# Attention and FFN units on 64x64 tiles from group 57 on, with upper and lower halves apart and three PSUM banks in a ring

## The chip, the cores and the metric

The kernel runs on the 8 cores of one Trainium2 chip. Every core has the same program and one of the 8 batch items, and no core talks to another. The time is the device time of the slowest core in microseconds, a median over runs. A core has TensorE (matrix products into the accumulator memory PSUM, eight banks of 128 partitions by 512 floats), VectorE and ScalarE (elementwise work, both read PSUM), GpSimd and SyncE (here only issuers of DMAs). In the profile these are PE, DVE, ACT, POOL and SP; PEld is the loading of TensorE's stationary operand.

## The reference

For each batch item, x is 2048 x 1024:

```
xn = layernorm(x)
q, k, v = xn Wq.T, xn Wk.T, xn Wv.T          # 16 heads of 64
attn = softmax((q k.T / 8) * mask)           # mask: 1 inside a "palace", sigmoid(w) outside
s = attn v
g = silu(relu(xn quant(W1).T + b1) quant(W2).T + b2)     # 1024 -> 4096 -> 1024
out = x + s * g
quant(W) = clip(round(W / (mean|W| + 1e-5)), -1, 1)
```

## The kernel before

Rows of x are permuted so that the mask becomes blocks. Layernorm, transposition and V for half of the heads come first. Then attention runs over 32 item pairs `itp` (8 pairs of heads x 4 blocks of 512 queries), each over 16 chunks of 128 keys. Two chunks are a *group*; there are 256 groups, numbered from 0.

TensorE's order is written out by hand in `tensor_program`. In each group: `scores` (L456: four matmuls on tiles of 64 rows x 128 columns, one head in the upper rows, the other in the lower), `pv` of the group before (L472: the product with V on strips of 128 rows x 32 columns, four strips beside each other), now and then `den` (L490: the denominators, a product with ones, on the same strips), and one *unit* (`unit`, L342 in `eight`): 8 x 4 matmuls on 128x32 strips that make a 128x512 block of K, of Q, or of one of the two FFN layers F1 and F2. So FFN work fills the groups while ScalarE exponentiates. Units that have no group left run after attention, in the *tail*, as plain 128x128 matmuls (L338).

PSUM: banks 0 to 3 hold scores (two chunks), bank 4 the numerators, bank 5 the denominators, and units alternate between banks 6 and 7:

```python
BANK = [6 + i % 2 if i < NATT else (i - NATT) % 8 for i in range(len(UNITS))]
```

ScalarE exponentiates each chunk (L560), and once per item pair takes the logarithm of the denominators and exponentiates its negative (L565, L571). VectorE copies units out of PSUM (`out_of_psum`), copies the numerators (`numerators`, L707), multiplies (`attended`), and quantises FFN weights (`quantise`, L697 and L702) behind every fourth FFN unit. For the first seven item pairs the denominators are summed by TensorE from the raw exponentials; from group 56 on VectorE adds exponentials pairwise (`tile_sum`, L713) and again (`four_sum`, L718), and TensorE sums the rest. Before a unit TensorE waits until the unit that had the bank before it has been copied out. The quantisation thresholds come from two units called THR, in group 23 and group 56. SyncE loads FFN weights in the order of `STAGE`; GpSimd loads the next Q and K weights when the units that used the last ones are done.

Of the kernel before, what the change touches and what calls it, by code (L numbers as in the profile page):

```python
# [25 lines left out]
ARENA = 206816  # L26
# [3 lines left out]
TR = 6  # L30
NRAW = 7
QR = 4
# [14 lines left out]
THR_SLOT = (23, 56)  # L47
# [3 lines left out]
def build_slots():  # L51
    slot = [None] * NGR
    for i in range(1, NITP):
        slot[8 * i - 3] = ("Q", i)
    for hp in range(1, HP):
        for ts, back in enumerate((16, 13, 10, 7)):
            slot[32 * hp - back] = ("K", hp, ts)
    for k in range(2):
        assert slot[THR_SLOT[k]] is None
        slot[THR_SLOT[k]] = ("THR", k)  # L60
    free = [g for g in range(NGR) if slot[g] is None]
    vs = [("V", tc) for tc in range(KC)]
    fs = list(FFN)
    for g in free:
        if vs:
            slot[g] = vs.pop(0)
        elif g >= FFN_FROM:
            slot[g] = fs.pop(0)
    return slot, fs


SLOT, TAIL = build_slots()
UNITS = PRE + [u for u in SLOT if u is not None] + TAIL
NPRE = len(PRE)
NATT = len(UNITS) - len(TAIL)
U_OF = {u: i for i, u in enumerate(UNITS)}
LASTF2 = [("F2", NQ - 1, dc, ts) for dc in range(DC) for ts in range(TS)]

BANK = [6 + i % 2 if i < NATT else (i - NATT) % 8 for i in range(len(UNITS))]

# [23 lines left out]
for _g in range(NGR + 1):  # L104
# [8 lines left out]
for _u in TAIL:  # L113
    if quant_after(F_OF[_u]) is not None:
        STAGE.append(("qz", quant_after(F_OF[_u])))
# [8 lines left out]
def build_nc():  # L124
# [35 lines left out]
    tt = [at(o + 2048 * i, 1024, BF16) for i in range(TR)]  # L160
    o += 2048 * TR
# [54 lines left out]
    ones32 = at(o, 32, BF16)  # L216
    o += 64
# [5 lines left out]
    def bank(i):  # L223
        return PS[:, 512 * i:512 * (i + 1)]
# [5 lines left out]
    def t_at(g):  # L230

        return g - 8 * NRAW + 1


    DEN = [("raw", g) for g in range(8 * NRAW)] + [("sum", g) for g in range(8 * NRAW, NGR, 4)]
    DEN_AT = {}
    for n, (kind, g) in enumerate(DEN):
        DEN_AT.setdefault(g + 2 if kind == "raw" else g + 5, []).append(n)
    DEN_OF = {g: n + 1 for n, (kind, g) in enumerate(DEN)}

    def den_end(itp):

        return DEN_OF[8 * itp + (7 if itp < NRAW else 4)]

# [15 lines left out]
    p_tr, p_v, p_u, p_s, p_pv, p_d = sem("p_tr"), sem("p_v"), sem("p_u"), sem("p_s"), sem("p_pv"), sem("p_d")  # L260

# [71 lines left out]
    def tensor_program(e):  # L333
# [13 lines left out]
        def unit(u):  # L347
            i = U_OF[u]
            out = bank(BANK[i])
            strips = NPRE <= i < NATT  # L350
# [80 lines left out]
        def scores(g):  # L431
            itp, j = g // 8, g % 8
            hp, qs = itp // TS, itp % TS
            if g == 0:
                e.wait_ge(a_xn, KC)
                e.wait_ge(a_v, KC)
            if j == 0:
                wait_out_of_psum(e, [("Q", itp)])
            if j % 2 == 0 and qs == 0:
                wait_out_of_psum(e, [("K", hp, j // 2)])  # L440
            q0, q1 = 256, 768
            step = None
            if j // 2 == qs:
                q0, step = (0, 512) if j % 2 == 0 else (256, 512)
            for kc in (2 * j, 2 * j + 1):
                gi = itp * KC + kc
                b = 2 * (kc % 2)
                if gi >= 2:
                    e.wait_ge(a_exp, gi - 1)
                for hh in range(2):  # L450
                    rows = slice(64 * hh, 64 * hh + 64)
                    if step is None:
                        rhs = qb[itp % 2][rows, q0:q1]
                    else:
                        rhs = qb[itp % 2].rearrange("p (b s c) -> p b s c", b=2, s=2)[rows, :, q0 // 256, :]
                    mm = e.matmul(bank(b + hh), kb[hp % 2][rows, kc * 128:(kc + 1) * 128], rhs,  # L456
                                  start=True, stop=True, tile_position=(64 * hh, 0))
                mm.then_inc(p_s, 1)

        def pv(g):  # L460
            itp, j = g // 8, g % 8
            hp = itp // TS
            if j == 0 and itp >= 1:
                e.wait_ge(v_n, itp)
            if g == HP // 2 * TS * 8:
                wait_out_of_psum(e, [("V", tc) for tc in range(KC)])
            for kc in (2 * j, 2 * j + 1):
                gi = itp * KC + kc
                e.wait_ge(a_exp, gi + 1)
                for q in range(4):  # L470
                    col = 128 * (hp * KC + kc) + 32 * q
                    mm = e.matmul(bank(4)[32 * q:32 * q + 32, :], vt[:, col:col + 32],  # L472
                                  pt[gi % PR][:, 512 * (q // 2):512 * (q // 2) + 512],
                                  start=(kc == 0), stop=(kc == KC - 1), tile_position=(0, 32 * q))
                mm.then_inc(p_pv, 1)

        def den(n):
            kind, g = DEN[n]
            itp = g // 8
            first = g % 8 == 0  # L480
            last = g % 8 == (7 if kind == "raw" else 4)
            if first and itp >= 1:
                e.wait_ge(v_d, itp)
            if kind == "raw":
                two = [pt[(2 * g) % PR], pt[(2 * g + 1) % PR]]
            else:
                two = [tt[g % TR], tt[(g + 2) % TR]]
                e.wait_ge(v_f, (g - 8 * NRAW) // 2 + 2)
            for q in range(4):
                mm = e.matmul(bank(5)[32 * q:32 * q + 32, :], ones32[:],  # L490
                              two[q // 2][:, 512 * (q % 2):512 * (q % 2) + 512],
                              start=first, stop=last, tile_position=(0, 32 * q))
            mm.then_inc(p_d, 1)

        e.wait_ge(v_c, 3)
        for g in range(NGR):
            scores(g)
            if g >= 1:
                pv(g - 1)
            for n in DEN_AT.get(g, []):  # L500
                den(n)
            if SLOT[g] is not None:
                unit(SLOT[g])
        pv(NGR - 1)
        for n, u in enumerate(TAIL):
            if n == 0:
                e.wait_ge(a_exp, NITP * KC)
            if n == 1:
                den(len(DEN) - 1)
            if n == 4:  # L510
                e.wait_ge(v_n, NITP)
            if n == 5:
                e.wait_ge(v_d, NITP)
            unit(u)


    def scalar_program(e):
# [32 lines left out]
        def exps(gi):  # L550
            b = 1024 * (gi % 2)
            e.wait_ge(p_s, gi + 1)
            if gi >= PR:
                e.wait_ge(p_pv, gi - PR + 1)
                old = (gi - PR) // 2
                if old < 8 * NRAW:
                    e.wait_ge(p_d, DEN_OF[old])
                else:
                    e.wait_ge(v_t, t_at(old))
# [3 lines left out]
        def ln_den(itp):  # L563
# [3 lines left out]
        def recip(itp, hh):  # L567
# [6 lines left out]
        for g in range(NGR):  # L574
            exps(2 * g)
            exps(2 * g + 1)
            if g >= 8 and g % 8 == 2:
                ln_den(g // 8 - 1)
            if g >= 8 and g % 8 in (3, 4):
                recip(g // 8 - 1, g % 8 - 3)  # L580
        ln_den(NITP - 1)
        recip(NITP - 1, 0)
        recip(NITP - 1, 1)
# [30 lines left out]
    def vector_program(e):  # L614
        e.memset(epsT[:], 1e-5).then_inc(v_c, 1)
        e.memset(ones32[:], 1.0).then_inc(v_c, 1)
# [92 lines left out]
        def tile_sum(g):  # L709
            e.wait_ge(a_exp, 2 * g + 2)  # L710
            if g - TR >= 8 * NRAW:
                e.wait_ge(p_d, DEN_OF[(g - TR) // 4 * 4])
            e.tensor_tensor(out=tt[g % TR][:], in0=pt[(2 * g) % PR][:], in1=pt[(2 * g + 1) % PR][:],  # L713
                            op=ALU.add).then_inc(v_t, 1)

        def four_sum(g):
            e.wait_ge(v_t, t_at(g + 1))
            e.tensor_tensor(out=tt[g % TR][:], in0=tt[g % TR][:], in1=tt[(g + 1) % TR][:],  # L718
                            op=ALU.add).then_inc(v_f, 1)

        def denominators(itp):
            e.wait_ge(p_d, den_end(itp))
# [6 lines left out]
        def attended(itp):  # L729
            hp, qs = itp // TS, itp % TS  # L730
            e.wait_ge(a_rc, 2 * itp + 2)
            for hh in range(2):
                e.tensor_copy(out=rcp[64 * hh + 32:64 * hh + 64, :],
                              in_=rcp[64 * hh:64 * hh + 32, :]).then_inc(v_rc, 1)
            e.wait_ge(v_rc, 2 * itp + 2)
# [36 lines left out]
        for g in range(NGR + 1):  # L772
# [3 lines left out]
            if g >= 8 and g % 8 == 0:  # L776
                numerators(g // 8 - 1)
            if g > 8 * NRAW:
                tile_sum(g - 1)
# [4 lines left out]
            if g >= 8 * NRAW + 2 and g % 2 == 0:  # L784
                four_sum(g - 2)
# [6 lines left out]
            if done in F_OF and quant_after(F_OF[done]) is not None:  # L792
                quantise(quant_after(F_OF[done]))
        for n, u in enumerate(TAIL):
            if n == 2:
                denominators(NITP - 1)
# [63 lines left out]
```

## Time and profile before

| | |
|---|---|
| median of 3 runs | 971.28 us (969.71 to 991.17) |
| span of the profiled execution, slowest core | 967.3 us |
| spans of the 8 cores | 965.1 to 967.3 us |
| PE busy | 930.9 us (96%), 12524 matmuls |
| DVE busy | 758.8 us (78%) |
| ACT busy | 627.5 us (65%) |
| from group 55 to the first tail unit | 235.44 to 816.83 us |

The span runs from the first to the last instruction of the core; the profiled execution has no time of its own beside it, and the median of the runs is 4.0 us longer than its span. A matmul's end is modelled, so a row of several matmuls includes the draining of the last one.

### The profile page before, as it was taken

How to read it: one execution, taken by the hardware profiler on the slowest of the kernel's cores; microseconds unless marked ns; L12 is line 12 of the kernel's file. 1: busy time of each engine (PE TensorE's matmuls, PEld its weight loads, DVE VectorE, ACT ScalarE, POOL GpSimd, SP SyncE). 2: the span in 40 equal slices, each digit the busy share in tenths (PEclk: the TensorE clock that was granted, in tenths of full speed). 3: DMA queues.
4: the chain of work that ended last, by engine and by line, in shares of the span. 5: the costliest groups of instructions: out<-in, count | busy, mean ns of one | idle time of the engine just before them, and what ended most of it. 6: DMA issues, size and time to landing. Idle time of an engine off the chain costs nothing.

```text
span 967.3 us, 32593 instructions; the slowest of 8 cores (965.1 to 967.3 us)
## 1 busy us (share of the span) xinstructions
PE 930.9 (96%) x12524; PEld 380.1 (39%) x12524; DVE 758.8 (78%) x1095; ACT 627.5 (65%) x739; POOL 27.4 (3%) x54
## 2 busy tenths in 40 slices
PE   2899999999999999999999999999999999999997
PEld 1443333333333333333333333333333333444443
DVE  3858879997788888888888888888788888732568
ACT  2566776777777777777777777777777775033322
POOL 0000000000000000000000000000000000100500
PEclk9999999999999999999999999999999999999999
DMA  8588696663110111121112110201110111631785
GB/s 211 145 228 258 238 297 207 228 222 113 35 45 26 44 47 46 45 46 45 28 43 46 46 46 25 62 30 46 35 46 25 45 46 46 170 114 66 207 286 183
DMA packets 30710, 100.71 MB, mean 104 GB/s; under 512 B 3680, under 2 KB 3680, under 8 KB 30304
## 3 DMA queue, kind: packets, MB, share of 16 engines
q1 hardware_dynamic: 20800, 75.56, 24.7%
q0 software_dynamic: 5152, 14.68, 7.4%
q10 hardware_dynamic: 4608, 8.39, 2.4%
q8 instruction: 104, 1.70, 0.7%
q14 instruction: 46, 0.38, 0.2%
HBM read 96.52 MB, written 8.39 MB: 108 GB/s over the span
## 4 chain that ended last, share of the span: by engine, by line
PE 86%; DVE 5%; DMA 4%; issue 3%; ACT 1%; DVEq 0%; SPq 0%; ACTq 0%
PE PS L342 41%; PE PS L472 14%; PE PS L456 13%; PE PS L338 11%; PE PS L371 3%; PE PS L490 2%; DMA arena<-xP 2%; DMA outT<-arena 2%; PE PS L413 2%; DVE arena L747 1%; ACT arena L560 1%; PE PS L404 1%; DVE arena L718 1%; DVE arena L683 0%; DVE arena L707 0%
## 5 line engine op out<-in xcount | busy, mean ns | idle before, releaser
L560 ACT ACTIVATE arena<-PS 128x1024 bf16<-128x1024 f32 x512 | 496.0, 1021 | 195.5 <-PE PS L456 195.5
L342 PE MATMUL PS<-arena 128*32 128x512 bf16 x7552 | 448.6, 379 | 1.1 <-DVE arena L667 1.1
L342 PEld LDWEIGHTS PS<-arena 128*32 128x32 bf16 x7552 | 203.2, 97 | 204.1 <-issue 1.8
L456 PE MATMUL PS<-arena 64*128 64x512 bf16 x1024 | 155.7, 381 | 2.8 <-ACT arena L560 2.6
L472 PE MATMUL PS<-arena 128*32 128x512 bf16 x2048 | 157.6, 384 | 0.3 <-DVE arena L707 0.3
L338 PE MATMUL PS<-arena 128*128 128x512 bf16 x672 | 151.2, 379 | 0.0
L713 DVE TENSOR_TENSOR arena<-arena 128x1024 bf16<-128x1024 bf16 x200 | 136.3, 681 | 0.4 <-ACT arena L560 0.4
L702 DVE SCALAR_TENSOR_TENSOR arena<-arena 128x1024 bf16<-128x1024 f32 x64 | 82.2, 1284 | 34.4 <-PE PS L338 24.8
L338 PEld LDWEIGHTS PS<-arena 128*128 128x128 bf16 x672 | 65.6, 98 | 79.3 <-issue 0.7
L667 DVE TENSOR_SCALAR arena<-PS,arena 128x512 bf16<-128x512 f32 x96 | 71.5, 746 | 17.6 <-PE PS L342 16.8
L718 DVE TENSOR_TENSOR arena<-arena 128x1024 bf16<-128x1024 bf16 x100 | 69.0, 690 | 7.8
L472 PEld LDWEIGHTS PS<-arena 128*32 128x32 bf16 x2048 | 31.6, 94 | 107.7 <-issue 107.3
L456 PEld LDWEIGHTS PS<-arena 64*128 64x128 bf16 x1024 | 29.9, 94 | 112.0 <-issue 111.6
L683 DVE TENSOR_REDUCE arena<-arena 128x1 f32<-128x2048 f32 x32 | 72.8, 2275 | 0.0
L596 ACT ACTIVATE arena<-PS,arena 128x512 bf16<-128x512 f32 x32 | 22.0, 687 | 51.9 <-PE PS L338 51.9
L679 DVE TENSOR_TENSOR arena<-arena,PS 128x512 bf16<-128x512 bf16 x64 | 43.6, 683 | 14.9 <-PE PS L342 10.1
L652 DVE TENSOR_SCALAR arena<-PS,arena 128x512 bf16<-128x512 f32 x32 | 24.0, 749 | 36.7 <-PE PS L342 36.1
L697 DVE TENSOR_SCALAR arena<-arena 128x1024 bf16<-128x1024 f32 x64 | 47.9, 748 | 0.8
L490 PE MATMUL PS<-arena 128*32 128x512 bf16 x424 | 41.4, 380 | 5.1 <-DVE arena L718 4.5
L605 ACT ACTIVATE arena<-PS 128x512 bf16<-128x512 f32 x32 | 19.1, 597 | 40.7 <-DVE arena L747 23.2
L571 ACT ACTIVATE arena<-arena 32x512 bf16<-32x512 f32 x64 | 39.7, 621 | 1.0
L413 PE MATMUL PS<-arena 128*128 128x512 bf16 x128 | 32.0, 396 | 4.7 <-DMA arena<-wvb 4.7
(51 smaller groups left out, 447.3 us busy)
## 6 DMA issues: line engine op xcount, KB each, us to landing
arena<-w1b SPq DMA_DIRECT2D x16, 1024.0 KB, 7.2
arena<-w1b SPq DMA_DIRECT2D x32, 512.0 KB, 3.7
arena<-w2b SPq DMA_DIRECT2D x16, 1024.0 KB, 7.4
arena<-w2b SPq DMA_DIRECT2D x32, 512.0 KB, 3.5
arena<-xP SPq DMA_DIRECT2D x16, 512.0 KB, 4.9
arena<-xT POOLq DMA_DIRECT2D x32, 256.0 KB, 10.0
outT<-arena ACTq DMA_DIRECT2D x32, 256.0 KB, 4.1
arena<-wvb POOLq DMA_DIRECT2D x2, 1024.0 KB, 14.8
```

Of the source, the lines that this page charges most:

```text
L338: mm = e.matmul(out, stationary[:, c * 128:(c + 1) * 128], moving[c], start=(first and c == 0), stop=(c == 7))
L342: mm = e.matmul(out[32 * q:32 * q + 32, :], stationary[:, c * 128 + 32 * q:c * 128 + 32 * q + 32], moving[c], start=(first and c == 0), st ...
L413: mm = e.matmul(bank(2 + tc % 2), xn[:, c * T + tc * 128:c * T + (tc + 1) * 128], wv[0][:, c * 512:(c + 1) * 512], start=(c == 0), stop=(c ...
L456: mm = e.matmul(bank(b + hh), kb[hp % 2][rows, kc * 128:(kc + 1) * 128], rhs, start=True, stop=True, tile_position=(64 * hh, 0))
L472: mm = e.matmul(bank(4)[32 * q:32 * q + 32, :], vt[:, col:col + 32], pt[gi % PR][:, 512 * (q // 2):512 * (q // 2) + 512], start=(kc == 0), ...
L490: mm = e.matmul(bank(5)[32 * q:32 * q + 32, :], ones32[:], two[q // 2][:, 512 * (q % 2):512 * (q % 2) + 512], start=first, stop=last, tile ...
L560: e.activation(out=pt[gi % PR][:], in_=PS[:, b:b + 1024], func=AF.Exp, scale=0.125, bias=-4.0).then_inc(a_exp, 1)
L667: e.tensor_scalar(out=h[:, fc * T + ts * 512:fc * T + (ts + 1) * 512], in0=src, scalar1=b1r[:, qi * FCQ + fc:qi * FCQ + fc + 1], scalar2=0 ...
L683: e.tensor_reduce(out=gred[:, i:i + 1], in_=gam[i % GR][:], axis=AX.X, op=ALU.add, apply_absolute_value=True).then_inc(v_gam, 1)
L702: e.scalar_tensor_tensor(out=wz[n % QR][:], in0=stg[n % SR][:], scalar=thr[k][:, 0:1], in1=lt[:], op0=ALU.is_gt, op1=ALU.subtract).then_in ...
L713: e.tensor_tensor(out=tt[g % TR][:], in0=pt[(2 * g) % PR][:], in1=pt[(2 * g + 1) % PR][:], op=ALU.add).then_inc(v_t, 1)
L718: e.tensor_tensor(out=tt[g % TR][:], in0=tt[g % TR][:], in1=tt[(g + 1) % TR][:], op=ALU.add).then_inc(v_f, 1)
```

## The change

From group 56 on (the 57th) every matmul of the attention stage is on a 64x64 tile: 64 rows of the contraction, 64 columns of output. What contracts over 128 rows is cut into an upper and a lower half that accumulate into the same bank. A unit is eight *shares* (c = 0 to 7); the lower half of a share is issued `LAG` = 10 shares behind its upper half, and waits on a semaphore (`p_uu`) that the unit's upper half raised. In the product with V the lower halves come some slots behind, with waits on `p_up`. Groups become pairs of steps t (key chunks) of twelve slots; slot 0 and 6 are scores. Units and denominators take turns on banks 6, 7 and 5 in a ring; an entry waits for what had its bank three entries ahead. A unit takes two steps of the ring, a denominator one, so units start at even steps until a denominator and at odd steps until the next. The denominators of an item pair become one entry, on ones of 64 columns, from four sums of four tiles; ScalarE takes the logarithm right out of PSUM, for all 128 partitions, and one exponential follows, so that VectorE's copies and additions for them go away. The second THR unit moves to group 55. Twelve units move from the ring to the tail (91 instead of 79). The first 56 groups keep their shapes.

The diff, cut to its core:

```diff
+G0 = 8 * NRAW
+T0 = 2 * G0
+NSTEP = NITP * KC
+LAG = 10
-THR_SLOT = (23, 56)
+THR_SLOT = (23, 55)
...
+    dens = [(16 * (i + 1) + 4, ("DEN", i)) for i in range(NRAW, NITP - 1)]
+    later.sort()
+    while t < NSTEP:
+        if dens and t >= dens[0][0]:
+            ring.append((t, dens.pop(0)[1]))
+            t += 1
+            continue
+        if later and t >= later[0][0]:
+            ring.append((t, later.pop(0)[1]))
+        else:
+            ring.append((t, fs.pop(0)))
+        t += 2
...
+RING_BANKS = [6 + NOLD % 2, 7 - NOLD % 2, 5]
+RING_BANK = {u: RING_BANKS[k % 3] for k, (t, u) in enumerate(RING)}
+SHARE = [(u, c) for t, u in RING for c in range(4 if u[0] == "DEN" else 8)]
+for _t, _u in RING:
+    if _u[0] != "DEN":
+        DONE.setdefault(_t + 4, []).append(_u)
...
+            for hh in range(2):
+                rows = slice(64 * hh, 64 * hh + 64)
+                for q in range(0, 128, cols):
+                    mm = e.matmul(bank(b + hh)[q:q + cols, :],
+                                  kb[hp % 2][rows, kc * 128 + q:kc * 128 + q + cols], queries(t, rows),
+                                  start=True, stop=True, tile_position=(64 * hh, q))
...
+        def pv_half(t, lower):
+            itp, kc = t // KC, t % KC
+            hp = itp // TS
+            if not lower:
+                if kc == 0:
+                    e.wait_ge(v_n, itp)
...
+                e.wait_ge(a_exp, t + 1)
+                if t % 2 == 0:
+                    e.wait_ge(p_pv, t)
+            elif t % 2 == 0:
+                e.wait_ge(p_up, t - T0 + 4)
+            rows = slice(64, 128) if lower else slice(0, 64)
+            for hh in range(2):
+                col = 128 * (hp * KC + kc) + 64 * hh
+                mm = e.matmul(bank(4)[64 * hh:64 * hh + 64, :], vt[rows, col:col + 64],
+                              pt[t % PR][rows, 512 * hh:512 * hh + 512],
+                              start=(kc == 0 and not lower), stop=(kc == KC - 1 and lower),
+                              tile_position=(rows.start, 64 * hh))
+            mm.then_inc(p_pv if lower else p_up, 1)
...
+        def wait_ring_bank(u):
+            old = RING[-3][1] if u[0] == "LAST" else RING_BEFORE[u]
+            if old[0] == "RAW":
+                e.wait_ge(v_d, NRAW)
+            elif old[0] == "DEN":
+                e.wait_ge(a_ln, old[1] + 1)
             else:
+                wait_out_of_psum(e, [old])
+
+        def unit_half(u, c, lower):
+            out = bank(RING_BANK[u])
+            if not lower and c == 0:
+                wait_ring_bank(u)
...
+            if lower and c == 0:
+                e.wait_ge(p_uu, ENTRY[u] + 1)
+            rows = slice(64, 128) if lower else slice(0, 64)
+            for q in (0, 64):
+                mm = e.matmul(out[q:q + 64, :], stationary[rows, c * 128 + q:c * 128 + q + 64],
+                              moving[rows, c * T + ts * 512:c * T + (ts + 1) * 512],
+                              start=(c == 0 and not lower), stop=(c == 7 and lower),
+                              tile_position=(rows.start, q))
...
+        su, sl = 0, -LAG
+        for t in range(T0, NSTEP + 4, 2):
...
+            first = t % KC == 2
+            after = t % KC == 4
+            for slot in range(12):
+                if slot % 6 == 0:
+                    if t + slot // 6 < NSTEP:
+                        scores(t + slot // 6, 64)
+                    continue
+                if t - 2 < NSTEP and slot in ((7, 8) if first else (4, 5)):
+                    pv_half(t - 2 + slot - (7 if first else 4), False)
+                else:
+                    share(su, False)
+                    su += 1
+                if t - 2 < NSTEP and first and slot == 11:
+                    pv_half(t - 2, True)
+                elif after and slot == 1:
+                    pv_half(t - 3, True)
+                elif t - 2 < NSTEP and not first and slot in (8, 9):
+                    pv_half(t - 10 + slot, True)
+                else:
+                    share(sl, True)
+                    sl += 1
...
+        def ln_den(itp):
+            e.wait_ge(p_d, den_at(itp))
+            e.wait_ge(a_rc, rc_at(itp - 1))
+            src = bank(RING_BANK[("DEN", itp)] if itp < NITP - 1 else LAST_DEN_BANK)
+            e.activation(out=lnd[:], in_=src, func=AF.Ln).then_inc(a_ln, 1)
...
+            elif itp >= NRAW:
+                if t % KC == 8:
+                    ln_den(itp)
+                if t % KC == 9:
+                    recip(itp)
...
+        for t in range(T0, NSTEP + 3):
+            itp = t // KC - 1
+            done = DONE.get(t, [])
+            if t == T0 + 4:
+                denominators(NRAW - 1)
+            for u in done:
+                out_of_psum(u)
+            if t % KC == 2:
+                numerators(itp)
+            if t % 2 == 1 and t >= T0 + 3:
+                tile_sum((t - 3) // 2)
+            if t % 4 == 2 and t >= T0 + 6:
+                four_sum((t - 6) // 2)
+            if t % KC == 11:
+                attended(itp)
+            for u in done:
+                if u in F_OF and quant_after(F_OF[u]) is not None:
+                    quantise(quant_after(F_OF[u]))
```

## Rows read from the trace of the kernel before

**Rows 1.** The page: busy time by engine, and the granted clock by slice.

```profile
PE 930.9 (96%) x12524; PEld 380.1 (39%) x12524; DVE 758.8 (78%) x1095; ACT 627.5 (65%) x739; POOL 27.4 (3%) x54
...
PEclk9999999999999999999999999999999999999999
```

**Rows 2.** Busy time of one stretch: length, PE, PEld, DVE, ACT, POOL, clock, DMA.

```profile
235.44:816.83 581.39, 576.76 (x9034) 226.51 (x9031) 486.37 (x751) 433.48 (x477) 5.28 (x10) 1.00 0.16 42
```

**Rows 3.** The timeline of one group: start, length, engine, line, operation, count, idle before.

```profile
246.77 0.60 PE L456 MATMUL PS<-arena 64*128 64x512 bf16 x4
...
247.31 0.61 PE L472 MATMUL PS<-arena 128*32 128x512 bf16 x8
247.37 1.94 ACT L560 ACTIVATE arena<-PS 128x1024 bf16<-128x1024 f32 x2 [0.21 <-PE PS L456]
...
247.75 1.90 PE L342 MATMUL PS<-arena 128*32 128x512 bf16 x32
...
249.58 0.60 PE L456 MATMUL PS<-arena 64*128 64x512 bf16 x4
249.77 0.75 DVE L667 TENSOR_SCALAR arena<-PS,arena 128x512 bf16<-128x512 f32 x1 [1.46 <-PE PS L342]
```

**Rows 4.** Waits from 245 to 816 us: total us, times, longest.

```profile
PEld PS L472 <- issue: 83.7, 197, 0.7
PEld PS L456 <- issue: 83.6, 197, 0.4
```

**Rows 5.** The timeline at the stage's ends, and the tail's matmuls from 820 to 900.

```profile
235.44 0.61 PE L456 MATMUL PS<-arena 64*128 64x512 bf16 x4
...
238.46 0.61 PE L456 MATMUL PS<-arena 64*128 64x512 bf16 x4
...
241.15 0.39 PE L456 MATMUL PS<-arena 64*128 64x512 bf16 x2 [0.52 <-ACT arena L560]
...
816.83 1.90 PE L338 MATMUL PS<-arena 128*128 128x512 bf16 x8
...
L338 PE MATMUL PS<-arena 128*128 128x512 bf16 x371 | 80.4, 379 | 0.0
```

**Rows 6.** VectorE's timeline: instructions that follow each other without a wait between.

```profile
502.95 0.75 DVE L667 TENSOR_SCALAR arena<-PS,arena 128x512 bf16<-128x512 f32 x1
503.61 0.68 DVE L713 TENSOR_TENSOR arena<-arena 128x1024 bf16<-128x1024 bf16 x1
...
809.22 0.75 DVE L697 TENSOR_SCALAR arena<-arena 128x1024 bf16<-128x1024 f32 x1
...
811.34 0.68 DVE L679 TENSOR_TENSOR arena<-arena,PS 128x512 bf16<-128x512 bf16 x1
...
817.26 0.68 DVE L707 CAST arena<-PS 128x512 bf16<-128x512 f32 x1
817.86 0.68 DVE L713 TENSOR_TENSOR arena<-arena 128x1024 bf16<-128x1024 bf16 x1
```

**Rows 7.** Groups of instructions from 500 to 592 us: busy us, mean ns.

```profile
L560 ACT ACTIVATE arena<-PS 128x1024 bf16<-128x1024 f32 x65 | 63.1, 1021 | 24.3 <-PE PS L456 24.2
...
L565 ACT ACTIVATE arena<-arena 64x512 f32<-64x512 f32 x4 | 2.5, 631 | 0.1
```

**Rows 8.** The timeline where TensorE waited for VectorE.

```profile
818.65 0.69 DVE L718 TENSOR_TENSOR arena<-arena 128x1024 bf16<-128x1024 bf16 x1
...
819.46 0.13 PEld L490 LDWEIGHTS PS<-arena 128*32 128x32 bf16 x4 [1.22 <-issue]
819.49 0.40 PE L490 MATMUL PS<-arena 128*32 128x512 bf16 x4 [0.76 <-DVE arena L718]
```

**Rows 9.** The timeline of the weight loads in the group of Rows 3.

```profile
246.77 0.11 PEld L456 LDWEIGHTS PS<-arena 64*128 64x128 bf16 x4 [0.42 <-issue]
...
247.30 0.12 PEld L472 LDWEIGHTS PS<-arena 128*32 128x32 bf16 x8 [0.42 <-issue]
```

More of the change, by code:

```diff
@@ L60, in build_slots @@
         slot[THR_SLOT[k]] = ("THR", k)
-    free = [g for g in range(NGR) if slot[g] is None]
     vs = [("V", tc) for tc in range(KC)]
     fs = list(FFN)
-    for g in free:
+    for g in range(G0):
+        if slot[g] is not None:
+            continue
         if vs:
@@ L103 @@
 STAGE = []
-for _g in range(NGR + 1):
+for _g in range(G0 + 1):
     STAGE += [("gam", i) for i in GAM_AT.get(_g, [])]
@@ L112 @@
             STAGE.append(("qz", quant_after(F_OF[SLOT[_g - 1]])))
-for _u in TAIL:
-    if quant_after(F_OF[_u]) is not None:
+for _u in IN_RING + TAIL:
+    if _u in F_OF and quant_after(F_OF[_u]) is not None:
         STAGE.append(("qz", quant_after(F_OF[_u])))
@@ L159, in build_nc @@
     o += 2048 * PR
-    tt = [at(o + 2048 * i, 1024, BF16) for i in range(TR)]
-    o += 2048 * TR
+    te = [at(o + 2048 * i, 1024, BF16) for i in range(NEV)]
+    o += 2048 * NEV
+    to = [at(o + 2048 * i, 1024, BF16) for i in range(2)]
+    o += 2048 * 2
     wq = at(o, 1024, BF16)
@@ L230, in t_at, with f_at, sum_tile, den_at @@
     def t_at(g):
[L232 to L243, printed above, removed]
+        return g - G0 + 1
+    def f_at(g):
+        return (g - G0) // 2 + 1
+    def sum_tile(g):
+        return te[g // 2 % NEV] if g % 2 == 0 else to[g // 2 % 2]
+    def den_at(itp):
+        return G0 + itp - NRAW + 1
+    def rc_at(itp):
+        return 2 * (itp + 1) if itp < NRAW else NRAW + itp + 1
     es = contextlib.ExitStack()
@@ L429, in tensor_program, with queries, scores @@
         unit(("K", 0, TS - 1))
[L431 to L434, printed above, removed]
+        def queries(t, rows):
+            itp, j = t // KC, t % KC // 2
+            if j // 2 != itp % TS:
+                return qb[itp % 2][rows, 256:768]
+            return qb[itp % 2].rearrange("p (b s c) -> p b s c", b=2, s=2)[rows, :, j % 2, :]
+        def scores(t, cols):
+            itp, kc = t // KC, t % KC
+            hp = itp // TS
+            b = 2 * (t % 2)
+            if t == 0:
@@ L435, in scores @@
                 e.wait_ge(a_xn, KC)
                 e.wait_ge(a_v, KC)
-            if j == 0:
+            if kc == 0:
                 wait_out_of_psum(e, [("Q", itp)])
[L439 to L449, printed above, removed]
-                for hh in range(2):
[L451 to L485, printed above, removed]
-            else:
[L487 to L493, printed above, removed]
+            if kc % 4 == 0 and itp % TS == 0:
+                wait_out_of_psum(e, [("K", hp, kc // 4)])
@@ new lines, in scores, with pv @@
+            if t >= 2:
+                e.wait_ge(a_exp, t - 1)
+            for hh in range(2):
[4 more added lines that the diff above has]
+                                  start=True, stop=True, tile_position=(64 * hh, q))
+            mm.then_inc(p_s, 1)
+        def pv(t):
+            itp, kc = t // KC, t % KC
+            hp = itp // TS
+            if kc == 0 and itp >= 1:
+                e.wait_ge(v_n, itp)
+            e.wait_ge(a_exp, t + 1)
+            for q in range(4):
+                col = 128 * (hp * KC + kc) + 32 * q
+                mm = e.matmul(bank(4)[32 * q:32 * q + 32, :], vt[:, col:col + 32],
+                              pt[t % PR][:, 512 * (q // 2):512 * (q // 2) + 512],
+                              start=(kc == 0), stop=(kc == KC - 1), tile_position=(0, 32 * q))
+            mm.then_inc(p_pv, 1)
@@ new lines, in raw_den @@
+        def raw_den(g):
+            itp = g // 8
+            if g % 8 == 0 and itp >= 1:
+                e.wait_ge(v_d, itp)
+            two = [pt[(2 * g) % PR], pt[(2 * g + 1) % PR]]
+            for q in range(4):
+                mm = e.matmul(bank(5)[32 * q:32 * q + 32, :], ones64[:, 0:32],
+                              two[q // 2][:, 512 * (q % 2):512 * (q % 2) + 512],
+                              start=(g % 8 == 0), stop=(g % 8 == 7), tile_position=(0, 32 * q))
+            mm.then_inc(p_d, 1)
@@ new lines, in den_half @@
+        def den_half(itp, c, lower):
+            if not lower and c == 0:
+                wait_ring_bank(("DEN", itp))
+                e.wait_ge(v_f, f_at(8 * itp + 6))
+            if lower and c == 0:
+                e.wait_ge(p_uu, ENTRY[("DEN", itp)] + 1)
+            rows = slice(64, 128) if lower else slice(0, 64)
+            for hh in range(2):
+                mm = e.matmul(bank(RING_BANK[("DEN", itp)])[64 * hh:64 * hh + 64, :], ones64[rows, :],
+                              sum_tile(8 * itp + 2 * c)[rows, 512 * hh:512 * hh + 512],
+                              start=(c == 0 and not lower), stop=(c == 3 and lower),
+                              tile_position=(rows.start, 64 * hh))
+            if c == 3:
+                mm.then_inc(p_d if lower else p_uu, 1)
@@ new lines, in last_den @@
+        def last_den():
+            itp = NITP - 1
+            e.wait_ge(v_f, f_at(8 * itp + 6))
+            wait_ring_bank(("LAST",))
+            for c in range(4):
+                for hh in range(2):
+                    mm = e.matmul(bank(LAST_DEN_BANK)[64 * hh:64 * hh + 64, :], ones64[:],
+                                  sum_tile(8 * itp + 2 * c)[:, 512 * hh:512 * hh + 512],
+                                  start=(c == 0), stop=(c == 3), tile_position=(0, 64 * hh))
+            mm.then_inc(p_d, 1)
@@ new lines, in wait_ring_bank @@
+        def wait_ring_bank(u):
[4 more added lines that the diff above has]
+                e.wait_ge(a_ln, old[1] + 1)
+            else:
+                wait_out_of_psum(e, [old])
+        def unit_half(u, c, lower):
+            out = bank(RING_BANK[u])
+            if not lower and c == 0:
+                wait_ring_bank(u)
+                if u[0] == "K" and u[2] == 0:
+                    e.wait_ge(d_wk, 16 * (u[1] + 1))
+                if u[0] == "Q" and u[1] % TS == 0:
+                    e.wait_ge(d_wq, 16 * (u[1] // TS + 1))
+                if u[0] in ("F1", "F2") and u[3] == 0:
+                    e.wait_ge(v_qz, F_OF[u] // 4 + 1)
+                if u[0] == "F2" and u[2] == 0:
+                    wait_out_of_psum(e, [("F1", u[1], fc, u[3]) for fc in range(FCQ)])
+            if u[0] == "K":
+                stationary, moving, ts = wk, xn, u[2]
+            elif u[0] == "Q":
+                stationary, moving, ts = wq, xn, u[1] % TS
+            elif u[0] == "F1":
+                stationary, moving, ts = wz[F_OF[u] // 4 % QR], xn, u[3]
+            else:
+                stationary, moving, ts = wz[F_OF[u] // 4 % QR], h, u[3]
+            if lower and c == 0:
+                e.wait_ge(p_uu, ENTRY[u] + 1)
+            rows = slice(64, 128) if lower else slice(0, 64)
+            for q in (0, 64):
[3 more added lines that the diff above has]
+                              tile_position=(rows.start, q))
+            if c == 7:
+                mm.then_inc(p_u if lower else p_uu, 1)
@@ L495, in tensor_program, with share @@
+        def share(s, lower):
+            if 0 <= s < len(SHARE):
+                u, c = SHARE[s]
+                if u[0] == "DEN":
+                    den_half(u[1], c, lower)
+                else:
+                    unit_half(u, c, lower)
         e.wait_ge(v_c, 3)
-        for g in range(NGR):
-            scores(g)
+        for g in range(G0):
+            scores(2 * g, 128)
+            scores(2 * g + 1, 128)
             if g >= 1:
-                pv(g - 1)
-            for n in DEN_AT.get(g, []):
-                den(n)
+                pv(2 * g - 2)
+                pv(2 * g - 1)
+            if g >= 2:
+                raw_den(g - 2)
@@ L572, in recip @@
                          scale=-1.0).then_inc(a_rc, 1)
[L574 to L580, printed above, removed]
+        def ln_den(itp):
[3 more added lines that the diff above has]
+            e.activation(out=lnd[:], in_=src, func=AF.Ln).then_inc(a_ln, 1)
+        def recip(itp):
+            e.wait_ge(a_ln, itp + 1)
+            e.wait_ge(v_s, itp)
+            e.activation(out=rcp[:], in_=lnd[:], func=AF.Exp, scale=-1.0).then_inc(a_rc, 1)
+        for t in range(NSTEP):
+            exps(t)
+            itp = t // KC - 1
+            if 0 <= itp < NRAW:
+                if t % KC == 5:
+                    ln_raw(itp)
+                if t % KC in (7, 9):
+                    recip_raw(itp, (t % KC - 7) // 2)
+            elif itp >= NRAW:
[3 more added lines that the diff above has]
+                    recip(itp)
         ln_den(NITP - 1)
-        recip(NITP - 1, 0)
-        recip(NITP - 1, 1)
+        recip(NITP - 1)
         def send(n):
@@ L730, in attended @@
             hp, qs = itp // TS, itp % TS
[L731 to L735, printed above, removed]
+            e.wait_ge(a_rc, rc_at(itp))
+            if itp < NRAW:
+                for hh in range(2):
+                    e.tensor_copy(out=rcp[64 * hh + 32:64 * hh + 64, :],
+                                  in_=rcp[64 * hh:64 * hh + 32, :]).then_inc(v_rc, 1)
+                e.wait_ge(v_rc, 2 * itp + 2)
             e.wait_ge(v_n, itp + 1)
@@ L771, in vector_program @@
         out_of_psum(("K", 0, TS - 1))
-        for g in range(NGR + 1):
+        for g in range(G0 + 1):
             done = SLOT[g - 1] if g >= 1 else None
```

91 lines of the change are left out of this document (57 added, 34 removed).

## Prediction, made before the changed kernel was run

> **What bounds the kernel now.** I read the busy table and the clock first. TensorE is busy 96% of the span, no other engine over 78%, and its clock stays at the upper of its two levels in every slice [rows 1]. So the time is TensorE's instruction stream, and the question is what in that stream is not arithmetic. The stage that the change rewrites lasts from 235.44 us (scores of group 55) to 816.83 us (first unit of the tail), 581.4 us [rows 2, 5].
>
> Next, one group in the timeline. Scores start at 246.77, the next scores at 249.58: 2.81 us for one group [rows 3]. In it TensorE streams twelve slots; I call a slot the time of one 512-column matmul, alone or with up to three others beside it on other tiles. In the tail 371 plain matmuls fill an 80 us window without idle time, 0.216 us each [rows 5]. Scores are 2 slots (four matmuls, two side by side), the product with V 2, the unit 8: 12 x 0.216 = 2.59. The other 0.22 us are the two changes of tile shape per group: weight loads stand still before the scores and before the product with V, 197 times each, for no cause that the trace names [rows 4]; a unit's 8 slots (1.73) take 1.83 until the next scores. Every fourth group also has a denominator slot, 0.05 per group. VectorE works 486 of the stage's 581 us [rows 2]: not the bound, but not far off.
>
> **The stage without new waits.** The diff's loop puts twelve slots in each pair of key chunks: 2 scores, 2 for the product with V, 8 of shares. All are 64x64, four to a slot, so no shape changes are left. The product with V and a unit keep their slots (half the rows, twice the columns per matmul); scores double their instructions but keep their 2 slots. Two hundred pairs: 200 x 2.59 = 518.0. The threshold group moves one place earlier and costs what it does now, 238.46 to 241.15 = 2.7 [rows 5]. Two raw denominators are 0.4. Lower halves lag ten shares, so one pair and two slots run with half the array at the end: 3.0. Sum 524.1, which is 57.3 less than 581.4. The price: a denominator is now four shares (half a unit), so the 24 of them push twelve units into the tail. The lists of the diff give 91 tail units against 79. Twelve x 8 x 0.216 = 20.7 more in the tail, and the last denominator takes 4 slots for 1, 0.65. Net **-35.9 us**.
>
> New weight loads: four of 64 columns per slot. Four or eight loads are started within 0.11 to 0.12 us now, at 32 as at 128 columns [rows 4, 9], so they fit a slot of 0.216; I put 0. ScalarE saves one of three small operations per 16 chunks; with exponentials at 0.97 us cadence it has room in 2.59. DMA queues: SP's and POOL's instructions and their order relative to the units stay; weights are staged two quantisations ahead, so 0.
>
> **The new waits, by a ledger.** TensorE is one queue: what waits there holds up the next scores and with them ScalarE, so each wait counts in full. Prices: from the end of a unit's slots to VectorE's start 0.29 (247.75 + 1.73 = 249.48, start 249.77) [rows 3]; from VectorE's end to TensorE's matmul 0.15 (819.34 to 819.49) [rows 8]; copying out a unit 0.75, the next instruction starting 0.66 later [rows 6]; sums and plain copies 0.61 apart, 0.68 long; a quantisation takes VectorE 2.12 until its next start (809.22 to 811.34) [rows 6]; exponential 0.60 after its scores start (246.77 to 247.37), the next 0.97 later [rows 3], 1.02 long, logarithm 0.63 [rows 7].
>
> Now a bank comes free after 18 shares and is used again after 24, where before two whole groups lay between. A unit begun at an even ring time ends in slot 2 of the pair four steps on, so VectorE may copy it from 0.65 + 0.29 = 0.94 us into that pair; at an odd one it ends in slot 7, from 2.02. VectorE's order per step is: unit, numerators, tile sum, four-sum, `attended`, quantisation. Denominators take half a pair, so the phase flips each 16 chunks: 12 boundaries are even, 12 odd.
>
> Even boundary. (1) Step 2: unit 0.94 to 1.60, then numerators 1.60 to 2.29, +0.15 = 2.44; the first product with V stands in slot 7, at 1.51: **0.93 us of wait**, because the unit is copied ahead of the numerators. (2) The units behind a denominator find their bank 5 slots (1.08) after its last matmul and need 0.29 + 0.75 + 0.15 = 1.19: 0.1, twice. (3) The third behind it takes the denominator's own bank, whose logarithm stands behind an exponential: 0.60 + 0.97 + 0.63 + 0.12 = 2.32 against slot 8 at 1.73: 0.6. Together 1.73. Odd boundary: the numerators come at 1.54 against 1.51, and (2) again, 0.23. Twelve of each: 23.5 us.
>
> Quantisations. The list puts 35 behind units of the ring. In most steps the 2.12 us is caught up before a bank is needed (0.15 us to spare at even steps). By the position in the 32 chunks, what is added is: step 0, three times, 0.8; step 2, three times, 1.1; step 17, five times, 2.1 (it stands directly ahead of the odd numerators); step 19, once, 0.8; step 21, three times, 1.3; step 30, three times, 0.44. Worked out once: at step 17 the copy starts at 2.02, tile sum at 2.68, quantisation 3.29 to 5.41, which is 2.82 into the next pair, numerators to 3.51, +0.15, against 1.51: 2.15 of wait. Sum 2.4 + 3.3 + 10.7 + 0.8 + 4.0 + 1.3 = 22.5.
>
> Waits 23.5 + 22.5 = 46. **Net -35.9 + 46 = +10.1 us.** The profiled span is 967.3, hence 977.4; the median of the runs, 971.28, lies 4.0 above that span, so 981.4. I take 981.
>
> A rule of the Trainium skill speaks against the change: "TensorEngine Tiling (Array Packing)", section "PSUM Bottleneck", says that tiling speeds up TensorE but not the copying out of PSUM, which may become the bottleneck. As a rule of throughput the trace does not bear it out: VectorE's 486 us [rows 2], from which the denominators' copies and additions go, fit a stage of 524 even undiminished, and the sum would stay at 935. The ledger brings it back as a rule of order: the copy is late, not too slow.
>
> **Rivals.** *A. VectorE is on time* (the rule of throughput alone): 971.3 - 35.9 = 935, up to 951 if a third of the waits remain. For it: VectorE is idle a sixth of the stage, and each wait is a few tenths against latencies that I read from single rows; 0.1 less in both would take away a dozen small waits. Against: 0.93 and 2.15 are far larger than those doubts.
>
> *B. TensorE waits on itself* (slower). Each pair the lower half of the product with V waits for the upper half to complete, two slots (0.43 us) after it. No row shows TensorE waiting on its own semaphore. Between the nearest rows: slot end to VectorE's start plus release, 0.29 + 0.15 = 0.44, gives 0.01 per pair; with the 0.385 that ScalarE takes after a scores slot (0.60 less one slot) 0.53, gives 0.10. I take 0, as no second engine is between; below nothing it cannot go, since nothing is removed. It decides from 0.43 us of latency on; at 0.10, 200 x 0.10 = 20 us, and 1001.
>
> *C. The tiles don't run four abreast.* Row pairs do (four score matmuls in 0.60) and column strips do (32 in 1.90) [rows 3]; both at once no row shows. If halves ran one after another, 2000 slots x 0.216 = +430, 1410.
>
> **Numbers.** The ledger, 959 (quantisations cost nothing) to 990: 0.55. A: 0.20. B, 991 to 1010: 0.22. C: 0.03. Of this kernel about 2% can be told from no change, 19.4 us: faster means under 951.9 (A, 0.20), slower over 990.7 (B and C, 0.25), the same 0.55. The range reaches into A and B until two in ten are out: 943 to 1003; the ledger's own is 959 to 990.
>
> **What would show it.** Right: the standstills of the weight loads gone and pairs without waits 2.59 us apart; TensorE waiting for the numerators' copy some 12 times about 0.9, some five times about 2, and 12 times about 0.6 for ScalarE's logarithm; waits of the ring together 35 to 55 us; 91 units in the tail. Wrong: pairs at 2.7 or more with VectorE ahead (B); waits under 25 us (A); slots of more than 0.22 (C). The most likely mistake is in the quantisations: a wait moves everything behind it, and VectorE catches up in it, which I counted only from one wait to the next.

## The result: 2.8% slower, and the profile after

The changed kernel takes 997.54 us (median of 4 runs, 996.2 to 999.26) against 970.79 for the kernel before (median of three): ratio 1.0281, 95% interval 1.0262 to 1.0299. One execution of the kernel before, at 991.17, and those in the experiments in which the cores of a die showed a lower granted clock and took longer, are left out. That is 26.8 us more, where I had predicted 10. The time lies in the range of 943 to 1003, but above the ledger's own 959 to 990, and "the same" was called likeliest where the chip says slower.

The page of the changed kernel (the lines that answer to [rows 1]) and the stretch from group 55 to the first tail unit and the tail (columns as in [rows 2]):

```profile
PE 924.9 (93%) x13228; PEld 586.2 (59%) x13228; DVE 708.0 (71%) x995; ACT 627.6 (63%) x714; POOL 27.3 (3%) x54
```

```profile
238.49:824.48 585.99, 547.86 (x9638) 422.38 (x9635) 423.67 (x637) 434.33 (x453) 5.30 (x10) 0.99 0.13 39
824.48:995.80 171.32, 165.37 (x770) 74.64 (x768) 101.15 (x137) 43.60 (x67) 17.45 (x32) 1.00 0.49 154
```

The stage, from the scores of group 55 on, lasts 586.0 us for 581.4: +4.6. From the first tail unit to the end it is 171.3 for 150.5: +20.9, the twelve units and the longer last denominator. The remaining 3.05 lie ahead of the stage, which starts at 238.49 instead of 235.44. Together 28.5, the difference of the two spans (995.8 and 967.3). The 3.05 come from group 50, in which the profiled core paused and then ran a unit (L391 here) at the lower clock, 3.57 us for 1.90:

```profile
222.64 0.47 PE L548 MATMUL PS<-arena 128*32 128x512 bf16 x2 [1.37 <-issue]
222.88 3.57 PE L391 MATMUL PS<-arena 128*32 128x512 bf16 x32
```

The profile names no cause of the pause. In this group two cores of the changed kernel lose time, 3.4 and 2.0 us, and one of the kernel before 0.9; on the other six group 55 starts at 233.1 to 234.9, as before (233.5 to 235.4). So it is not shown that the change brings it.

Away from waits the ring runs as computed. Scores in the changed kernel's timeline:

```profile
513.25 0.53 PE L502 MATMUL PS<-arena 64*64 64x512 bf16 x4
...
514.55 0.53 PE L502 MATMUL PS<-arena 64*64 64x512 bf16 x4
...
515.84 0.53 PE L502 MATMUL PS<-arena 64*64 64x512 bf16 x4
...
517.14 0.53 PE L502 MATMUL PS<-arena 64*64 64x512 bf16 x4
```

They start 1.295 us apart, two per pair: 2.59 us, twelve slots of 0.216 with nothing between, where [rows 3] had 2.81. The loss is in waits. TensorE's waits in the changed kernel (total us, times, longest):

```profile
PE PS L536 <- DVE arena L883: 24.8, 17, 2.2
...
PE PS L612 <- ACT arena L738: 4.5, 12, 0.5
...
PE PS L612 <- DVE arena L843: 4.3, 6, 1.2
```

17 times the product with V (L536) waited for the numerators' copy (L883), 12 times a unit (L612) for the logarithm (L738), and now and then for the copying of a unit (L843). These rows count idle time only after the modelled draining of the matmul before. The full delay is what a slot starts later than 0.216 us after the last one; summed over all matmul rows of the ring it is 63.5 us. The rest of the stage is 522.5 us, against 524.1 predicted. So in the stage one term failed: the waits, 46 in the prediction.

An even boundary, and the copy that TensorE waits for, in the timeline:

```profile
500.42 0.69 DVE L821 CAST arena<-PS 128x512 bf16<-128x512 f32 x1 [1.20 <-PE PS L612]
...
500.69 0.41 PE L502 MATMUL PS<-arena 64*64 64x512 bf16 x4
501.03 0.68 DVE L883 CAST arena<-PS 128x512 bf16<-128x512 f32 x1
...
502.07 0.40 PE L536 MATMUL PS<-arena 64*64 64x512 bf16 x2 [0.97 <-DVE arena L883]
```

VectorE had been idle for 1.20 us, waiting for the unit whose copy stands ahead of the numerators'; the numerators had long been ready. The copy ends at 501.71 and TensorE starts 0.36 later, not 0.15 as in [rows 8].

An odd boundary with a quantisation (L873 and L878) ahead of it:

```profile
427.56 0.75 DVE L873 TENSOR_SCALAR arena<-arena 128x1024 bf16<-128x1024 f32 x1
...
428.03 0.53 PE L502 MATMUL PS<-arena 64*64 64x512 bf16 x4
428.48 1.28 DVE L878 SCALAR_TENSOR_TENSOR arena<-arena 128x1024 bf16<-128x1024 f32 x1 [0.17 <-DVE arena L873]
...
429.69 0.68 DVE L883 CAST arena<-PS 128x512 bf16<-128x512 f32 x1
...
430.73 0.40 PE L536 MATMUL PS<-arena 64*64 64x512 bf16 x2 [2.17 <-DVE arena L883]
```

From the scores at 428.03 to the next slot are 2.70 us instead of 0.22: a delay of 2.49. And right behind it, in the busy times of 4 us (clock in the third column from the end):

```profile
431.00:435.00 4.00, 4.00 (x48) 2.82 (x46) 1.35 (x2) 1.02 (x1) 0.00 (x0) 0.57 0.31 118
```

The granted clock is at the lower of its two levels for most of that stretch, and eight slots take twice their time, 1.7 us. This core has two such stretches in the ring, 3.4 us; the kernel before had none.

### The profile page after: what moved, and what is told of

It reads as the page before. It is cut to its first block, busy times and chain, and to the rows that moved or that the text cites. A ratio compares the mean times of both kernels' runs of the same rounds, so it can differ in the third digit from the quotient of the medians.

```text
span 995.8 us, 34241 instructions; the slowest of 8 cores (991.3 to 995.8 us)
## 1 busy us (share of the span) xinstructions
PE 924.9 (93%) x13228; PEld 586.2 (59%) x13228; DVE 708.0 (71%) x995; ACT 627.6 (63%) x714; POOL 27.3 (3%) x54
## 4 chain that ended last, share of the span: by engine, by line
PE 84%; issue 6%; DVE 5%; DMA 2%; ACT 2%; DVEq 0%; ACTq 0%; SPq 0%
PE PS L612 30%; PE PS L387 16%; PE PS L502 10%; PE PS L536 9%; PE PS L391 6%; PE PS L420 3%; PE PS L515 3%; PE PS L561 2%; DMA arena<-xP 2%; PE PS L462 2%; DVE arena L883 1%; PE PS L548 1%; DVE arena L889 1%; ACT arena L720 1%; ACT arena L738 1%
## 5 line engine op out<-in xcount | busy, mean ns | idle before, releaser
L720 ACT ACTIVATE arena<-PS 128x1024 bf16<-128x1024 f32 x512 | 517.8, 1023 | 200.0 <-PE PS L502 194.1
L612 PE MATMUL PS<-arena 64*64 64x512 bf16 x6016 | 517.0, 378 | 12.9 <-ACT arena L738 4.5
L612 PEld LDWEIGHTS PS<-arena 64*64 64x64 bf16 x6016 | 305.3, 107 | 89.7 <-issue 42.2
L536 PE MATMUL PS<-arena 64*64 64x512 bf16 x1608 | 253.5, 379 | 25.1 <-DVE arena L883 24.8
L502 PE MATMUL PS<-arena 64*64 64x512 bf16 (+1 forms) x1824 | 223.4, 378 | 2.3 <-ACT arena L720 2.1
L387 PE MATMUL PS<-arena 128*128 128x512 bf16 x768 | 172.0, 379 | 0.0
L536 PEld LDWEIGHTS PS<-arena 64*64 64x64 bf16 x1608 | 102.6, 106 | 52.3 <-issue 40.5
L387 PEld LDWEIGHTS PS<-arena 128*128 128x128 bf16 x768 | 75.0, 98 | 91.0 <-issue 0.8
L502 PEld LDWEIGHTS PS<-arena 64*64 64x64 bf16 (+1 forms) x1824 | 86.4, 106 | 42.6 <-issue 27.7
L843 DVE TENSOR_SCALAR arena<-PS,arena 128x512 bf16<-128x512 f32 x96 | 71.7, 748 | 52.6 <-PE PS L612 48.2
L878 DVE SCALAR_TENSOR_TENSOR arena<-arena 128x1024 bf16<-128x1024 f32 x64 | 82.2, 1284 | 34.4 <-PE PS L387 24.8
L391 PE MATMUL PS<-arena 128*32 128x512 bf16 x1152 | 70.1, 386 | 1.1 <-DVE arena L843 1.1
L561 PE MATMUL PS<-arena 64*64 64x512 bf16 x384 | 57.1, 378 | 0.0
L391 PEld LDWEIGHTS PS<-arena 128*32 128x32 bf16 x1152 | 31.7, 98 | 32.9 <-issue 2.8
L873 DVE TENSOR_SCALAR arena<-arena 128x1024 bf16<-128x1024 f32 x64 | 47.8, 746 | 1.1 <-DVE arena L878 0.5
```

Of the source, the lines that this page charges most:

```text
L387: mm = e.matmul(out, stationary[:, c * 128:(c + 1) * 128], moving[c], start=(first and c == 0), stop=(c == 7))
L391: mm = e.matmul(out[32 * q:32 * q + 32, :], stationary[:, c * 128 + 32 * q:c * 128 + 32 * q + 32], moving[c], start=(first and c == 0), st ...
L502: mm = e.matmul(bank(b + hh)[q:q + cols, :], kb[hp % 2][rows, kc * 128 + q:kc * 128 + q + cols], queries(t, rows), start=True, stop=True, ...
L536: mm = e.matmul(bank(4)[64 * hh:64 * hh + 64, :], vt[rows, col:col + 64], pt[t % PR][rows, 512 * hh:512 * hh + 512], start=(kc == 0 and no ...
L561: mm = e.matmul(bank(RING_BANK[("DEN", itp)])[64 * hh:64 * hh + 64, :], ones64[rows, :], sum_tile(8 * itp + 2 * c)[rows, 512 * hh:512 * hh ...
L612: mm = e.matmul(out[q:q + 64, :], stationary[rows, c * 128 + q:c * 128 + q + 64], moving[rows, c * T + ts * 512:c * T + (ts + 1) * 512], s ...
```

## The experiments

All kernels compute the whole result. The first four were timed together, beside a kernel before of 969.6 us. Differences are to the changed kernel's 997.54, which was timed earlier, beside a kernel before of 970.8; so 1 us of a difference can come from that.

**1. The late wait last.** Before the first product with V of an item pair TensorE waits three times in a row; the numerators come last in time but stood first.

```diff
             if not lower:
-                if kc == 0:
-                    e.wait_ge(v_n, itp)
                 ...
                 e.wait_ge(a_exp, t + 1)
                 if t % 2 == 0:
                     e.wait_ge(p_pv, t)
+                if kc == 0:
+                    e.wait_ge(v_n, itp)
```

In `unit_half`, `wait_ring_bank(u)` likewise moves behind the waits for weights.

> In the changed kernel TensorE's first matmul after the numerators' copy starts 0.36 us after that copy's end, where I had taken 0.15; three waits of TensorE stand in a row there, the late one first. This kernel puts the late wait last (in the product with V, and in the units that have two or three waits). Theory (each further wait in a row costs TensorE about 0.1 us after the late one is satisfied): the releases fall to 0.15, 24 x 0.21 at the numerators and some 15 x 0.1 at units, together -6.5 us, about 991. Rival (the longer release belongs to VectorE's copy, whose end is written later): no change, 997 within 1.

Measured 988.6 and 988.7 (two runs): -8.9. The same two rows of its timeline:

```profile
498.37 0.68 DVE L883 CAST arena<-PS 128x512 bf16<-128x512 f32 x1
...
499.19 0.40 PE L536 MATMUL PS<-arena 64*64 64x512 bf16 x2 [0.76 <-DVE arena L883]
```

The copy ends at 499.05 and TensorE starts 0.14 later. So the copy's end was not late: two further waits that had long been satisfied cost 0.21 us. Over the changed kernel's delays it goes by number: 0.15 from the end of the releasing instruction with one wait, 0.25 with two, 0.36 with three. The logarithm (L738) shows it, first ahead of a unit that also waits for its quantised weights, then of one with no other wait:

```profile
414.67 0.59 ACT L738 ACTIVATE arena<-PS 128x512 f32<-128x512 f32 x1
...
415.51 0.40 PE L612 MATMUL PS<-arena 64*64 64x512 bf16 x2 [0.46 <-ACT arena L738]
...
510.36 0.59 ACT L738 ACTIVATE arena<-PS 128x512 f32<-128x512 f32 x1
...
511.10 0.40 PE L612 MATMUL PS<-arena 64*64 64x512 bf16 x2 [0.35 <-ACT arena L738]
```

It ends at 415.26 and 510.95; TensorE starts 0.25 and 0.15 later. The ring's waits fall from 63.5 to 56.3 us; the theory's 6.5 was a little low.

**2. Numerators first.**

```diff
-            for u in done:
-                out_of_psum(u)
             if t % KC == 2:
                 numerators(itp)
+            for u in done:
+                out_of_psum(u)
```

> VectorE copies the numerators ahead of the unit in the step in which both are due. Theory (the 12 waits at even boundaries, 16.4 us in the trace, come from VectorE's order alone): they vanish, -15 to -16 us, about 982, with the odd boundaries (14.9 us) unchanged. Rival (VectorE is the bound there, the wait only moves on to the unit's bank or the denominator): at most half comes back, 989 or more.

Measured 985.1: -12.4, nearer to the theory's -15 than to the rival's. The 12 even boundaries fall from 16.4 to 4.4 us of delay. What remains are three of 1.3, where a quantisation stands in the step before, and three of 0.1 to 0.2. Some comes back elsewhere: the bank of the first unit behind a denominator costs 6.3 for 4.6, and the profiled core had three stretches of lower clock instead of two (over the 8 cores there are 18 in both kernels). The odd boundaries stay at 14.9. The wait was VectorE's order, and a small part moved on.

**3. Quantisations placed.** At each of the steps 8, 9, 12 and 13 of an item pair the next quantisation runs if the buffer it writes is free and none ran at the step before (`QZ_AT`, worked out ahead), instead of behind every fourth FFN unit.

```diff
-            for u in done:
-                if u in F_OF and quant_after(F_OF[u]) is not None:
-                    quantise(quant_after(F_OF[u]))
+            if t in QZ_AT:
+                quantise(QZ_AT[t])
```

> The 35 quantisations of the ring are put at steps 8, 9, 12 or 13 of an item pair instead of behind every fourth FFN unit. Theory (a quantisation ahead of the numerators or of a bank that is needed within a pair is what makes the long waits, and the 2.5 us waits bring the two stretches of half clock): of the 63.5 us of waits, 5 x 2.15 at odd boundaries, 3.4 of half clock and 11 at the other places go, -25 us, about 972, and no stretch of half clock between the first and the last group. Rival (VectorE's total work is the bound, so the waits only move): within 5 us of 997. Rival on the clock (the half clock comes from TensorE's denser stream): the stretches stay.

Measured 975.4 (median of four): -22.1. TensorE's waits for the numerators (L895 in this kernel, for L548):

```profile
PE PS L548 <- DVE arena L895: 11.7, 12, 1.1
```

Twelve where there were 17, the longest 1.1 instead of 2.2. The odd boundaries fall from 14.9 to 4.1 us of delay and the ring's delays from 63.5 to 42.7. No core has a stretch of lower clock in the ring any more, with the same dense stream, so that rival is out. The theory's -25 was 3 too much: at other steps some 3 us of new waits came.

**4. The logarithm earlier**, at even boundaries ahead of chunk 8's exponential:

```diff
-                if t % KC == 8:
+                if t % KC == 8 - (ENTRY_T[("DEN", itp)] % KC == 4):
                     ln_den(itp)
```

> At even boundaries ScalarE takes the denominators' logarithm ahead of the exponential of chunk 8 instead of behind it. Theory (the wait of the third unit behind a denominator is ScalarE's order): 12 waits of 0.70 vanish, -8.4 us, about 989. Rival (the exponential that is now later holds up the next scores or the product with V): within 3 us of 997.

Measured 988.5: -9.1. The twelve delays in slot 8 of chunk 8's pair are gone; one of 0.8 appears elsewhere. The theory holds.

**5. All four together**, beside a kernel before of 969.9 us.

> All four edits of order together: late waits last, numerators ahead of the unit, quantisations at steps 8, 9, 12 or 13, the logarithm ahead of chunk 8 at even boundaries. No arithmetic is changed. Theory (the waits are a matter of order and add up): of the 63.5 us of waits in the ring, what stays is the copying of the two units behind each denominator, 48 x 0.14 to 0.27, and some 3 us at odd boundaries, together 12 to 14; the ring then lasts about 538 us, the time is 945 to 950, faster than the kernel before. Rival (VectorE or ScalarE runs out once TensorE stops waiting, new waits come): 960 or more.

Measured **947.94 us** (946.65 to 948.8), ratio to the kernel before 0.977, interval 0.975 to 0.979: 2.3% faster than before and 5% faster than the changed kernel, without a change of arithmetic. Its page, and its ring and tail:

```profile
PE 913.0 (96%) x13228; PEld 581.8 (61%) x13228; DVE 709.7 (75%) x995; ACT 626.9 (66%) x714; POOL 27.3 (3%) x54
```

```profile
240.40:776.50 536.10, 534.32 (x9617) 416.29 (x9617) 425.28 (x637) 432.46 (x452) 5.28 (x10) 1.00 0.14 42
776.50:947.30 170.80, 165.29 (x770) 74.55 (x768) 100.61 (x136) 43.61 (x67) 17.41 (x32) 1.00 0.47 155
```

The ring, from group 56 on, lasts 536 us, of which 15.3 are delays, mostly the copies of the two units behind each denominator (0.13 to 0.42 each); in the changed kernel it lasts 584. VectorE and ScalarE work as long in it as there (425 and 432 us, 423 and 433 there) and the ring is still 48 us shorter: neither is the bound. The tail stays 20.3 longer than before.

**6. Scores on 64x128 tiles in the ring**, run once; the rest is the changed kernel.

```diff
-                        scores(t + slot // 6, 64)
+                        scores(t + slot // 6, 128)
```

> The changed kernel, but its scores in the ring are on tiles of 64 rows x 128 columns as before the change, so that the shape changes before and after each of the two score slots of a pair. Theory (each change of shape costs TensorE 0.11 us): four per pair, 200 x 0.44 = 88 us, part of it inside waits that are there anyway, 1065 to 1085. Rival (the change of shape costs nothing in itself, and the 0.22 us per group of before came from its order): 997.

Measured 1062.1: +64.6, 3 below the range that was expected. Its scores away from waits:

```profile
520.36 0.39 PE L502 MATMUL PS<-arena 64*128 64x512 bf16 x2
...
521.89 0.39 PE L502 MATMUL PS<-arena 64*128 64x512 bf16 x2
...
523.41 0.39 PE L502 MATMUL PS<-arena 64*128 64x512 bf16 x2
...
524.94 0.39 PE L502 MATMUL PS<-arena 64*128 64x512 bf16 x2
```

1.527 us apart, 0.232 more than with one shape: 0.116 for each of two changes. Two hundred pairs make 93 us; about 28 of it lay inside waits that were there anyway, since a slower TensorE gives VectorE time: the ring's other delays are 36 us here, for 63.5. "TensorEngine Tiling (Array Packing)" of the Trainium skill, section "Key Properties", says that a change of tiling mode drains TensorE; this run agrees in that each change costs time, 0.116 us, but does not show that it is the draining.

## Why the prediction was too low

*What held.* Twelve slots per pair without loss, the new shape at full rate, the shape changes' 0.22 us per group gone (run 6 puts them back), 12 units and 20.9 us in the tail: the stage without waits and the tail came out within 2 us. Of the 1.6 in the stage, 0.9 is a row that I misread. In the kernel before, the group at 238.46, with the thresholds, ends where the next scores start:

```profile
240.23 0.39 PE L456 MATMUL PS<-arena 64*128 64x512 bf16 x2
```

So it costs 1.77 us and not 2.7; the row at 241.15 is the second chunk of the group behind it. In the changed kernel it takes 1.77 as well, from 238.49 to 240.26.

The places and causes of the waits held too. The prediction named the numerators behind the unit's copy (12 times 0.93; measured 1.17, and three of the 12 with a quantisation ahead 1.9), the logarithm (12 times 0.6; measured 0.67) and the quantisation at step 17 (five times 2.15; measured 2.49). The rule of the Trainium skill that the prediction weighed ("TensorEngine Tiling (Array Packing)", section "PSUM Bottleneck") is a rule of order here: run 5 does the same copies without the waits.

*What failed* is the step "Waits 23.5 + 22.5 = 46". By place, in us:

| place | predicted | measured |
|---|---|---|
| even boundaries, numerators | 13.6 | 16.4 |
| odd boundaries, numerators | 11.1 | 14.9 |
| logarithm | 7.2 | 8.5 |
| two units behind a denominator | 12.9 | 16.9 |
| other places | 1.3 | 3.4 |
| lower clock | 0 | 3.4 |
| sum | 46.1 | 63.5 |

The waits were put 17.4 us too low; the whole prediction, 981.4, lies 16.1 below 997.5. The other terms nearly cancel: -1.6 in the rest of the stage, -0.5 in the tail, +3.05 on the profiled core ahead of the stage, and -2.3 because the median lies 1.7 above the profiled span here, where 4.0 was added. Three things were missing in the prices of the waits.

First, the release of 0.15 us, "from VectorE's end to TensorE's matmul", came from one row in which TensorE waited for one thing. In the ring the late wait has two satisfied ones behind it at the numerators, and one or two at some of the units, at 0.105 each. Run 1 takes them away: 7.2 us of delays.

Second, the clock. The prediction read one level in [rows 1] and kept it for a kernel with waits of over 2 us. Over the 8 cores, the places behind the five longest waits hold 18 stretches of lower clock out of 40 possible, at 1.7 us each. The ring has none elsewhere, and none on any core in runs 3 and 5, where those waits are gone. "TensorE: Matmul & The Clock Gate" of the Trainium skill, Part 1, says that the throttled state is the default and activity releases it; the trace agrees, in that a pause came ahead of each fall. Why 22 equally long waits brought no fall, no run here shows.

Third, the start of a copy, 0.29 us behind a unit's last slot. Behind a wait the lower halves run about 0.1 us after the upper ones, and the end of a unit is a lower half's. At the second unit behind a denominator it makes 0.25 instead of 0.1, 12 x 0.15 = 1.8. No run isolates this, and some 5 us of the 17.4 stay spread over places with 0.1 to 0.2 more than the ledger, unassigned.

*The rivals.* A (VectorE on time) was wrong: the waits were larger, not smaller. B had the right side and the wrong mechanism. TensorE's waits on its own halves cost nothing alone, since pairs run at 2.59; they count only when they stand behind a late wait. C was wrong: four tiles run abreast. The 0.25 for slower rested on B and C, and should have rested on the ledger's own errors: all of its waits used the same two prices, read from a row each, so their errors add up instead of cancelling.

## What to carry to other kernels

When a change leaves one engine without slack, write the other engines' order down step by step beside it: a copy one place too early or a 2 us job at a fixed interval is free until a bank is due within a pair. Moving four such steps turned 2.8% slower into 2.3% faster, so a structure is not judged before its order is fitted to it. Put the wait that is satisfied last behind the others, and price a wait from a row with the same number of waits.

## What the runs showed of the hardware that I had not expected

A wait of TensorE that is already satisfied costs 0.105 us when it stands behind one that is late (0.15, 0.25 and 0.36 us for one, two and three), and nothing that can be seen when none of them is late. Delays of 2.5 us in a stream that is busy otherwise were followed by the lower clock in 18 of 40 cases in the changed kernel, and delays of 2.3 us in 12 of 40 in run 1; the 24 delays of 1.9 to 2.1 us on the changed kernel's 8 cores were not, in any case.
